# The first expert tile formed on the chip by 0/1 products, and the additions of twelve tiles split over two arrays

**Trace summary.** The page is one execution under the profiler, slowest core; times in us unless marked ns, Lnnn a source line. Parts: engine busy times, 40 slices in busy tenths (PEclk is TensorE's granted clock), DMA queues, the critical chain, the costliest instruction groups (busy, mean ns, idle before and its releaser), DMA issues.

```text
span 312.2 us, 6244 instructions
## 1 busy us (share of the span) xinstructions
PE 272.3 (87%) x2027; PEld 247.0 (79%) x2027; DVE 119.3 (38%) x379; ACT 91.3 (29%) x279; POOL 107.5 (34%) x119
## 2 busy tenths in 40 slices
PE   8999889998862299999999999999999999999600
PEld 8887677777651299999999999999999999999500
DVE  4899685668667162221222222222222222222100
ACT  3005525544302023222222233323322222223200
POOL 4378744623557637411111120111111111113130
PEclk9999999997775559999999999999999999999955
DMA  7967999999995993599999889999899988881210
GB/s 259 389 184 246 283 312 289 259 343 387 392 384 154 348 344 97 103 353 376 377 370 323 291 261 323 277 279 269 260 306 328 296 276 267 263 257 18 33 20 14
DMA packets 50819, 82.80 MB, mean 265 GB/s; under 512 B 3984, under 2 KB 22672, under 8 KB 50672
## 3 DMA queue, kind: packets, MB, share of 16 engines
q1 hardware_dynamic: 44464, 75.27, 74.0%
q0 software_dynamic: 4736, 6.13, 10.1%
q10 hardware_dynamic: 1600, 1.15, 1.3%
HBM read 64.50 MB, written 18.04 MB: 264 GB/s over the span
## 4 chain that ended last, share of the span: by engine, by line
DMA 39%; PE 37%; issue 10%; DVE 4%; POOL 3%; POOLq 2%; ACT 2%; DVEq 0%; ACTq 0%
DMA out<-space 37%; PE ps L1347 8%; PE ps L1360 7%; PE ps L1130 4%; PE ps L1150 2%; PE ps L1244 2%; DMA space<-x_rows,who_id 2%; PE ps L1160 2%; PE ps L1221 2%; PE ps L1209 2%; POOL x_sorted L345 2%; PE ps L1196 2%; PE ps L1100 1%; PE ps L1107 1%; DVE kspace L830 1%
## 5 line engine op out<-in xcount | busy, mean ns | idle before, releaser
L551 POOL DMA_INDIRECT out<-space x25 | 38.9, 1556 | 139.7 <-issue 104.9
L1347 PEld LDWEIGHTS ps<-space,wslots 128*128 128x128 f32 x544 | 66.2, 199 | 1.8 <-issue 1.0
L1347 PE MATMUL ps<-space,wslots 128*128 128x128 f32 x544 | 66.4, 283 | 0.6 <-DVE space L1018 0.6
L708 ACT ACTIVATE space<-ps,wslots 128x128 f32<-128x128 f32 x136 | 38.9, 369 | 95.3 <-PE ps L1347 95.3
L1360 PE MATMUL ps<-wslots,space 128*128 128x256 f32 x272 | 61.5, 379 | 0.0
L1360 PEld LDWEIGHTS ps<-wslots,space 128*128 128x128 f32 x272 | 50.4, 190 | 6.1
L1018 DVE COPY space<-ps 128x256 f32<-128x256 f32 x25 | 10.6, 425 | 83.2 <-PE ps L1336 83.2
L1347 PEld LDWEIGHTS ps<-space,kspace 128*128 128x128 f32 x256 | 29.8, 192 | 0.4
L708 ACT ACTIVATE space<-ps,kspace 128x128 f32<-128x128 f32 x64 | 18.3, 369 | 39.7 <-PE ps L1347 39.7
L1347 PE MATMUL ps<-space,kspace 128*128 128x128 f32 x256 | 29.9, 275 | 0.0
L1060 DVE SCALAR_TENSOR_TENSOR space<-ps,wrow,b2w 128x256 f32<-128x256 f32 x25 | 12.1, 484 | 45.1 <-PE ps L1360 45.1
(11 more groups left out here) (151 smaller groups left out, 295.2 us busy)
## 6 DMA issues: line engine op xcount, KB each, us to landing
wslots<-in_w1exp SPq DMA_DIRECT2D x17, 1028.0 KB, 7.2
wslots<-in_w2exp SPq DMA_DIRECT2D x17, 1024.0 KB, 9.3
x_sorted<-blank SPq DMA_DIRECT2D x1, 10600.0 KB, 41.3
kspace<-in_w1exp SPq DMA_DIRECT2D x8, 1028.0 KB, 6.5
kspace<-in_w2exp SPq DMA_DIRECT2D x8, 1024.0 KB, 8.9
space<-x_sorted SPq DMA_DIRECT2D x22, 132.5 KB, 3.7
vspace<-in_b SPq DMA_DIRECT2D x1, 2048.0 KB, 15.4
space<-in_x_dim SPq DMA_DIRECT2D x5, 384.0 KB, 8.4
```

Of the source, the lines that this page charges most:

```text
L551: pool.indirect_dma_start(out=out[:, :], out_offset=bass.IndirectOffsetOnAxis(ap=xg[:, k, AT_TOK:ROW_W].bitcast(u32), axis=0), in_=ysb[:, ...
L708: o = A.activation(hid[:, k % 2, fc, :], ps[:, 2 * (k % 2) + half, f * P:(f + 1) * P], ACT.Gelu, bias=wslot(k)[:, b1_at(fc):b1_at(fc) + 1])
L1347: o = mm(ps[:, 2 * (k % 2) + half, f * P:(f + 1) * P], wslot(k)[:, w1_at(c, fc):w1_at(c, fc) + P], xgT[:, k % 2, c, :], start=(c == 0), st ...
```

**Timings so far.**

| what | value |
|---|---|
| median of 3 runs | 310.96 us (310.17 to 313.98) |
| profiled execution | 314.04 us, span 312.2 us |
| TensorE busy | 272.3 us, 87% of the span |
| VectorE, ScalarE, GpSimd busy | 119.3, 91.3, 107.5 us |
| chain that ended last, by line | DMA out<-space 37% |
| additions (line 551) | 25, landing 3.6 to 8.5 us after issue, median 6.5 |

**Task.**

```python
# x: the normalised rows of h, 16 experts, TOP_K = 4, F = 1024
logits = -dist2 + jnp.einsum('bld,ed->ble', x, rw) + rb
topv, topi = jax.lax.top_k(logits, TOP_K)
w = jax.nn.softmax(topv, axis=-1)
hidden = jax.nn.gelu(jnp.einsum('bld,efd->blef', x, w1) + b1, approximate=False)
exp_out = jnp.einsum('blef,edf->bled', hidden, w2) + b2
sel = jnp.take_along_axis(exp_out, topi[..., None], axis=2)
fused = jnp.sum(w[..., None] * sel, axis=2)
h = h + fused
```

**Modification.** Tile 0: its 0/1 matrix (`at0`, now fp32) is multiplied directly with the normalised rows `xa` in SBUF, ten products that give the tile already transposed; nothing is gathered for it. Tiles 1 to 3 are gathered from x_rows, and the gate weights of all four come out of products with the 0/1 matrices (three bf16 parts), so x_notes is gone. VectorE's routing work is put in another order, and the projection of the last group goes tile by tile. The load of the sixth weight slot waits for the gathers of tiles 1 and 2; the full b2 comes later, and six rows of it (`b2_first`) earlier. Additions 0 to 11 go to `out` and to a second array `odd_sum` in turn, each waiting only for the one two before; one DMA then adds `odd_sum` to `out`, and additions 12 to 24 follow one by one as before.

```diff
-FIRST = 3
+FIRST = 4
+SPLIT = 2 * RING
+ASK = 5
...
+            for i in range(RING - 2):
+                load_weights(i)
+            sp.wait_ge(v_ps, 4)
+            sp.dma_start(b2_first, b2[0:RING, :].rearrange("e n -> (e n)").partition_broadcast(P)).then_inc(b2_first_in, 16)
...
+            for i in range(1, 3):
+                sp.wait_ge(found_in[i], 16)
+            load_weights(RING - 1)
             sp.wait_ge(scattered, 16 * ROW_TILES * TOP_K)
             for i in range(FIRST, RING):
                 sp.dma_start(xg[:, i, 0:ROW_W], x_sorted[i * E_TILES * P:(i * E_TILES + 1) * P, :]).then_inc(xg_in[i], 16)
+            sp.wait_ge(o_ps, B // 2)
+            sp.dma_start(b2_rows, b2.rearrange("e n -> (e n)").partition_broadcast(P)).then_inc(b2_in, 16)
...
+            scatter(pool, 2, (0,))
             pool.wait_ge(rows_out, 16 * ROW_TILES)
+            pool.wait_ge(pads_out, 16)
+            take_rows(1, 1)
+            take_rows(2, 1)
+            scatter(pool, 2, (1, 2, 3))
             scatter(pool, 3, (0, 1))
+            take_rows(3, 2)
             scatter(pool, 3, (2, 3))
+            scatter(pool, 4)
...
             def add_rows(i, k):
+                to = who_id[:, k:k + 1] if isinstance(i, int) and i < FIRST else xg[:, k, AT_TOK:ROW_W].bitcast(u32)
+                odd = isinstance(i, int) and i % 2 == 1
                 pool.indirect_dma_start(
+                    out=(odd_sum if odd else out)[:, :], out_offset=bass.IndirectOffsetOnAxis(ap=to, axis=0),
+                    in_=ysb[:, k, :], in_offset=None, compute_op=ALU.add).then_inc(added[1 if odd else 0], 16)
+
+            pool.wait_ge(odd_blank, 16 * (ROW_TILES + 1))
+            for i in range(SPLIT):
+                if i >= 2:
+                    pool.wait_ge(added[i % 2], 16 * (i // 2))
+                    pool.sem_inc(retired, 1)
                 pool.wait_ge(y_ready, i + 1)
+                add_rows(i, i % RING)
+            for j in range(2):
+                pool.wait_ge(added[j], 16 * (SPLIT // 2))
+                pool.sem_inc(retired, 1)
+            pool.dma_start(out[0:TOK, :], odd_sum[0:TOK, :], accum_op=ALU.add, max_dma_last_dim=4608).then_inc(merged, 16)
+            pool.wait_ge(merged, 16)
...
+            place(*GROUPS[2])
+            find_rows(0, 3, 5).then_inc(at0_ready, 1)
+            find_rows(1, 2, 5).then_inc(at_ready, 1)
+            find_rows(2, 2, 5).then_inc(at_ready, 1)
+            place_rows(*GROUPS[1])
+            dve.wait_ge(sel_ps, 1)
+            name_rows(slice(1, 3), ps[:, 6, AT_SEL:AT_SEL + 4].rearrange("p (i n) -> p i n", n=2))
+            name_ids(slice(1, 3), 1)
...
+            def first_rows(t0, t1):
+
+                for c in range(DCH):
+                    for t in range(t0, t1):
+                        n = rows_of(t)
+                        o = mm(ps[:, 1 + 4 * c, 0:P], xa[0:n, t, c * P:(c + 1) * P], at0[0:n, t, :],
+                               start=(t == 0), stop=(t == ROW_TILES - 1))
+                return o
+
+            pe.wait_ge(at0_ready, 1)
+            pe.wait_ge(at0_pool, 1)
+            pe.wait_ge(x2_ready, 3)
+            first_rows(0, 3)
             positions(*GROUPS[2])
+            pe.wait_ge(x2_ready, ROW_TILES)
+            pe.wait_ge(at0_ready, 2)
+            first_rows(3, ROW_TILES).then_inc(xgT_ps, 1)
...
-            tile_T(0, 0, 1, True)
-            pe.wait_ge(sel_read, FIRST)
             up(0, 0, 1)
+            ask_gates()
+            pe.wait_ge(sel_read, 1)
             for i in range(RING):
```

More of the change, by code:

```diff
@@ L259, in build, with bits @@
         _o += (2 + RING) * D + 2 * F
-        is_at = [space[:, _o + i * ROW_TILES * P // 2:_o + (i + 1) * ROW_TILES * P // 2].bitcast(bf16).rearrange("p (t n) -> p t n", n=P)
-                 for i in range(FIRST)]
-        _o += FIRST * ROW_TILES * P // 2
+        W_free = W_sb[:, :, :].rearrange("p c n -> p (c n)")
+        at0 = W_free[:, 0:ROW_TILES * P].rearrange("p (t n) -> p t n", n=P)
+        def bits(cols):
+            return cols.bitcast(bf16).rearrange("p (t n) -> p t n", n=P)
+        HALF = ROW_TILES * P // 2
+        is_at = [bits(space[:, _o:_o + HALF]), bits(W_free[:, 2 * HALF:3 * HALF]), bits(W_free[:, 3 * HALF:4 * HALF]),
+                 bits(space[:, _o + HALF:_o + 2 * HALF])]
+        _o += 2 * HALF
+        b2_first = wattn_sb[:, :, :].rearrange("p c n -> p (c n)")
         tri = space[:, _o:_o + E * E].rearrange("p (a b) -> p a b", b=E)
@@ L269, in build @@
         place_of = sb("place_of", [P, ROW_TILES, FIRST])
-        about = sb("about", [P, ROW_TILES, 2], bf16)
+        about = sb("about", [P, ROW_TILES, FIRST, ASK], bf16)
+        gate = sb("gate", [P, ROW_TILES, FIRST])
+        gate_of = sb("gate_of", [P, FIRST])
         found = sb("found", [P, FIRST])
@@ L308, in build @@
         found_in = [sem(f"found_in{i}") for i in range(FIRST)]
[L309 to L313, removed]
+        rows_out, pads_out, places_set, who_set, b2_first_in = (
+            sem(n) for n in ("rows_out", "pads_out", "places_set", "who_set", "b2_first_in"))
+        place_ready, at0_ready, at0_pool, at0_copied, at_ready, sel_ps, sel_read, id_ready, parts_ready = (
+            sem(n) for n in ("place_ready", "at0_ready", "at0_pool", "at0_copied", "at_ready", "sel_ps", "sel_read", "id_ready",
+                             "parts_ready"))
         w1_in = [sem(f"w1_in{k}") for k in range(RING)]
@@ L316, in build @@
         xg_in = [sem(f"xg_in{k}") for k in range(RING)]
-        xgT_ps, xgT_ready, up_ps, act_ready, y_ps, y_ready, added = (
-            sem(n) for n in ("xgT_ps", "xgT_ready", "up_ps", "act_ready", "y_ps", "y_ready", "added"))
+        xgT_ps, xgT_ready, up_ps, act_ready, y_ps, y_ready = (
+            sem(n) for n in ("xgT_ps", "xgT_ready", "up_ps", "act_ready", "y_ps", "y_ready"))
+        added = [sem(f"added{j}") for j in range(2)]
+        retired, odd_blank, merged = sem("retired"), sem("odd_blank"), sem("merged")
         block = ctx.enter_context(nc.Block())
@@ L437, in tiles_from @@
                                  ).then_inc(w2_in[k], 16)
-                    sp.wait_ge(added, 16 * (i - (RING - 1)))
+                    sp.wait_ge(retired, i - (RING - 1))
                     sp.dma_start(xg[:, k, 0:ROW_W], x_sorted[bass.ds(at * P, P), :]).then_inc(xg_in[k], 16)
@@ L550, in add_rows @@
             def add_rows(i, k):
+                to = who_id[:, k:k + 1] if isinstance(i, int) and i < FIRST else xg[:, k, AT_TOK:ROW_W].bitcast(u32)
+                odd = isinstance(i, int) and i % 2 == 1
                 pool.indirect_dma_start(
[L552 to L556, removed]
-                pool.wait_ge(y_ready, i + 1)
-                add_rows(i, i)
+                    out=(odd_sum if odd else out)[:, :], out_offset=bass.IndirectOffsetOnAxis(ap=to, axis=0),
[5 more added lines that the diff above has]
+                    pool.sem_inc(retired, 1)
+                pool.wait_ge(y_ready, i + 1)
+                add_rows(i, i % RING)
[4 more added lines that the diff above has]
+            pool.wait_ge(merged, 16)
             pool.wait_ge(tables_ready, 1)
             used = pool.value_load(used_i[0:1, 0:1], min_val=SURE_TILES, max_val=TILES)
-            with pool.Fori(1, (TILES + SLACK) // RING) as r:
+            with pool.Fori(SPLIT // RING, (TILES + SLACK) // RING) as r:
                 for pair in range(0, RING, 2):
@@ L569, in _ @@
                                 add_rows(r * RING + k, k)
+                                pool.wait_ge(added[0], 16 * (r * RING + k + 1 - SPLIT // 2))
+                                pool.sem_inc(retired, 1)
         @block.scalar
@@ L699, in _ @@
             A.activation(warm[:, 1:2], warm[:, 1:2], ACT.Gelu)
-            act.wait_ge(rows_ready, ROW_TILES)
-            for t in range(ROW_TILES):
-                act.dma_start(x_notes[t * P:t * P + rows_of(t), :], xa[0:rows_of(t), t, D:ROW_W]).then_inc(notes_out, 16)
+            act.wait_ge(xgT_ps, 1)
+            for c in range(DCH):
+                o = A.copy(xgT[:, 0, c, :], ps[:, 1 + 4 * c, 0:P])
+            o.then_inc(xgT_ready, 1)
+            act.wait_ge(at0_ready, 2)
+            act.wait_ge(at0_pool, 1)
+            A.copy(is_at[0][:, :, :], at0[:, :, :]).then_inc(at0_copied, 1)
             def gelu_tile(i, k):
@@ L941, in name_rows @@
[L941 to L946, removed]
+                n = t1 - t0
+                at = at0 if i == 0 else is_at[i]
+                return V.tensor_tensor(at[:, t0:t1, :], places[:, None, :].broadcast_to([P, n, P]),
+                                       place_of[:, t0:t1, i:i + 1].broadcast_to([P, n, P]), ALU.is_equal)
@@ L957, in place, with place_rows @@
-                if t1 == ROW_TILES:
-                    find_rows(0)
+                    scalar=1.0, in1=M[:, t0:t1, 0:FIRST], op0=ALU.add, op1=ALU.mult).then_inc(place_ready, n)
+                if t0 == 0:
+                    dve.wait_ge(brow_ps, 1)
+                    dve.wait_ge(gw_act, 1)
```

(98 more changed lines are left out.)

116 lines of the change are left out of this document (57 added, 59 removed).

**Outcome.** New time over old: 0.9671, so faster.

The kernel took 301.82 us (median of 4 runs, 300.23 to 303.65) beside 312.21 us for the kernel before (4 runs, 310.17 to 313.98). The ratio is 0.9671, 95% interval 0.9578 to 0.9764, so about 10.3 us less. The profiled execution after took 300.23 us with a span of 298.2 us; before it was 314.04 us and 312.2 us, so the spans of this pair of profiles are 14.0 us apart, more than the ratio says. Executions come in a faster and a slower state, and the ratios in this document compare fast ones alone, so they are not exactly the quotients of the medians (for the kernel with only the sixth slot loaded late, further down, they rest on two of its ten runs), while the profiles of that kernel and of the kernel before are of slow executions.

The account below looks back on a forecast made before the run. Two chains bound the expert part: TensorE's tile every 7.24 us and the serial additions behind it. A start about 8 us earlier and less backlog made a gain of 8 to 11 us: 302.5 us, range 297.5 to 308.5.

Parts of the forecast that it names:

- the first tile starts without a trip through DRAM: Between last places and first w1 product: 3 to 4 us instead of 12.5, without tile 0's 7.22 us gather.
- The products for the gate weights: On TensorE, before the first result: the gate products take 1 to 2 us.
- the late slot: Tile 1's gather, issued at about 102, should land by near 108 with the sixth weight slot out of its way.
- The merge: Behind the twelfth addition: moves 590 KB in 6 to 12 us under load; the thirteenth then starts at 206 to 212.
- 8.05 us for each later addition: From the thirteenth addition: 8.05 us each until weights stop near 267, then 5.13; the last at 291 to 294.
- two arrays as what saves: First twelve additions keep up with TensorE; twelfth issued about 192, lands near 200; thirteenth starts 8 to 14 us earlier.
- The start: Head of the expert part: first result near 112.5, about 8 us earlier, and all tiles move with it.
- The end: Additions behind the results: less backlog, last addition at 291 to 294, whole gain 8 to 11 us.
- its first term: The earlier start of the expert part: first result and all tiles about 8 us earlier.
- the second: Less backlog of additions at the end: twelve keep up with TensorE, then the merge, then 8.05 us each.

**Why the prediction was right, and which step was not.**

**The main cause: the first tile starts without a trip through DRAM.** It was forecast that the ten 0/1 products replace the 7.2 us gather, that the first product with w1 starts 3 to 4 us behind the last places instead of 12.5, and that all results come about 8 us earlier. In the trace it starts 4.3 us behind them. The products for the gate weights then take 1.8 us of it back (forecast: 1 to 2), and from the last places to the last result the kernel takes 189.8 us instead of 196.7, 6.9 us less. From the last projection, which ends the attention part, it is 201.1 instead of 208.3, 7.2 us of the 13.8 us between the two profiles. The first result came only 6.7 us earlier, as VectorE was still at the tile tables when the product was there; from the second on it is 8.9 us.

The times bear it out from both sides. With the two arrays, the merge and GpSimd's own semaphore all taken out of the new kernel again, it took 301.4 us, ratio 0.9634 (0.9531 to 0.9736), as good as the whole change with 0.9671 (0.9578 to 0.9764). With these same pieces put into the kernel before, without the early start, it took 306.2 us, ratio 0.9866 (0.9815 to 0.9917), and the two intervals do not overlap. The early start, with what else stayed in, carries the gain.

**What in the start does it.** In the kernel before, loading the sixth weight slot (and b2) behind the gathers, and nothing else, brought the first product with w1 only 1.5 us closer to the places and the last result 1.9 us; by its time, ratio 0.9853 (0.9738 to 0.9967), it was worth some 4 us, of which 2 are not seen in the trace. In the new kernel, loading that slot early again left tile 0's start as it was, but tile 1's gather then kept TensorE waiting 3.15 us, and the way to the last result was 2.5 us longer; its time, 300.1 us and ratio 0.9717, was no worse. So the products give most of the start, and the late slot saves tile 1 a wait. I had counted on both. The Trainium skill, page "TensorE: Matmul & The Clock Gate", section "Why this matters for your kernels", advises against idle gaps between bursts of products since the clock drops behind them; the trace of the kernel with the early slot agrees, with a granted clock of 1.00 before that wait and 0.53 behind it, and 4.99 us for products that take 3.62 us at full clock.

**The merge was sized well.** Forecast at 6 to 12 us, it landed 8.32 us after issue, and the thirteenth addition started at 210.6 us within the forecast 206 to 212. The Trainium skill, page "DMA: Bandwidth & Descriptors", section "Anatomy of one DMA — SWDGE (gpsimd) path", fits one DMA that GpSimd issues as 2.0 us plus its bytes over 436 GB/s; that gives an estimate of 3.4 us for 590 KB, and the measured 8.32 us, of a transfer from DRAM to DRAM that adds, with weights streaming beside it, decides.

**The step that failed: 8.05 us for each later addition, and two arrays as what saves.** I carried the old spacing over and expected the last addition at 291 to 294 us of the span; it was issued at 288.2, from a thirteenth addition inside its forecast. The additions behind the merge were 7.40 us apart, which makes 4.6 us over seven of them. Nor was it the two arrays that shortened the backlog. At the thirteenth addition they had gained next to nothing: it started 12.3 us behind its own result, where it was 12.7 before; the merge had used up what they saved. With one array instead, and the rest of the change kept, the thirteenth started 7.2 us behind its result, and the last addition waited for its result alone.

What shortened the spacing is a detail of the change that I had passed over. GpSimd now sees an addition land and raises a semaphore of its own before its next addition, and SyncE (before it loads a later tile's rows) and VectorE (before it writes a later result) wait on that one, no longer on the DMA's. This alone, put into the kernel before, moved the last addition from 8.0 to 1.4 us behind the last result and took 304.1 us, ratio 0.972 (0.9616 to 0.9824), against 306.2 us and 0.9866 (0.9815 to 0.9917) for the two arrays with the merge. Three profiles in which SyncE and VectorE wait on the DMA's semaphore have 8.05, 8.05 and 8.07 us from addition to addition (thirteenth to twentieth), and these additions land 6.70 to 6.71 us after issue on average; five with GpSimd's have 7.04 to 7.52 us and 5.76 to 6.24 us. In the new kernel it no longer decides the time: with one array and the old hand-over it took 301.4 us (0.9634) beside 300.1 us (0.9719) with GpSimd's, within the intervals, as the last addition was 3.9 us behind its result rather than 1.4.

The two levers do not add up: the early start alone reached 0.9634, the hand-over alone 0.972, both with one array 0.9719. Once the last addition waits only for the last result, a closer spacing of the additions has nothing left to give. Their intervals, 0.010 to 0.015 to each side, do not rank these three.

**Why the number came out all the same.** The start was forecast at 8 us and gave 7.2 (8.9 between the two profiles, with the drift). The end was forecast at up to 3 us more and gave 4.8 in the profiles. Between the two profiles the last addition moved by 13.8 us, more than the 8 to 11 forecast; the medians are 10.3 us apart. The time of 302.5 us was right by its first term. That the second came out near its size is luck: it was put down to two arrays, which saved nothing, and the hand-over that did it was not in the sum.

**What stays open.** Why an addition lands sooner when SyncE is told by GpSimd. The row load and the weight loads of SyncE shift only some 0.1 us against the addition in the timelines, and no run isolates more; nor does one tell SyncE's wait from VectorE's. Writing six more additions out of the loop was not tried by itself. In the new kernel with one array and the old hand-over the written-out additions are 6.9 us apart and those in the loop 8.07; from a landing to the next issue it takes 0.27 us written out and 1.28 to 1.60 us in the loop, which is nearly all of the difference. The new order of VectorE's routing work and the last projection tile by tile were not run by themselves either; from the last projection to the last places the two profiles have 11.7 us before and 11.4 after.

**What to carry to other kernels.**

A gather through DRAM of rows that are still in SBUF can be a product with a 0/1 matrix. Here it stood at the head of a pipeline without gaps, and every later result moved with it (6.9 us at the last one). Before a serial chain is split over two targets that must be merged, price the merge against the backlog at that point, and measure the unsplit chain with everything else of the change in place. When several engines wait for the same DMA, try a semaphore that the issuing engine raises for the others; in the kernel before it was worth at least as much as the second array with its merge, for a reason that is still open. And in a serial chain on GpSimd, measure from a landing to the next issue: here it was 1.3 to 1.6 us in the loop and 0.3 us where the additions were written out.

**What was not expected of the hardware.**

- The additions' landing while weights stream differs with how the other engines are released: for the thirteenth to nineteenth, 6.70 to 6.71 us on average in three profiles against 5.76 to 6.24 us in five, with the same instruction on GpSimd and the same sizes of transfers.
- TensorE's clock in the routing differs from run to run with the same code up to there. In the kernel with one array the granted clock was 0.50 in all slices of 4 us from 84 to 104; with the hand-over taken back, which touches only later work, it was 0.57 to 0.90 from 84 to 104. The latter's way from the last projection to the last result was 198.2 us, against 202.5, and all of the 4.3 us arose before the first result. That the clock made them is not shown, but such a difference between two profiles is more than most of the effects discussed here.
- Once weights have stopped, an addition takes the same from issue to issue whatever the hand-over: 5.13 us in the kernel before (five from 276.28 to 301.95) and 5.15 us after (five from 262.41 to 288.17).
